# First scores of a windowed attention in blocks of 32 queries over 160 keys, with the mask added on TensorE

## What was changed

The first scores of a pair are no longer computed over all 256 keys of two blocks. For j > 0 each group of 32 queries (its own 32 output partitions) is multiplied with the 160 keys from the first that its first query sees to the last that its last query sees. The mask, which concerns only the first and the last 32 of the 160, is added by a matmul for each group (the negated identity times a table of large numbers, for both heads at once). For j = 0 one matmul adds the causal mask for both heads. VectorE takes the maxima of both heads with one reduction straight from PSUM; the masked copy in SBUF is gone. The order of the steps is the same.

```diff
+        G = 32
+        WIN = P + G
-        masked = sb("masked", [P, 4, 2, 2 * P], BF16)
+        def s1_ps(j, i):
+            lo = (3 + i % 2) * BANK
+            keys = WIN if j > 0 else P
+            return psum[:, lo:lo + 2 * keys].rearrange("p (h k) -> p h k", h=2)
...
                 wait(pe, s_m, n - 1)
-                keys = P * blocks(j)
-                dst = psum[:, (3 + i % 2) * BANK:(3 + i % 2) * BANK + 2 * keys].rearrange("p (h k) -> p h k", h=2)
-                for hh in range(2):
-                    h = 2 * i + hh
-                    last = mm(dst[:, hh, :], qT[:, j % 2, h * P:(h + 1) * P], kT[:, 0, (j + 1) * P - keys:(j + 1) * P])
+                dst = s1_ps(j, i)
+                if j == 0:
+                    mm(dst, w["nidentb"][:, :], w["causalb"][:, :].unsqueeze(1).broadcast_to([P, 2, P]), True, False)
+                    for hh in range(2):
+                        h = 2 * i + hh
+                        last = mm(dst[:, hh, :], qT[:, 0, h * P:(h + 1) * P], kT[:, 0, 0:P], False, True)
+                else:
+                    edges = dst.rearrange("p h (m c) -> p h m c", c=G)[:, :, 0:WIN // G:WIN // G - 1, :]
+                    for g in range(P // G):
+                        r = slice(g * G, (g + 1) * G)
+                        mm(edges[r], w["nidentb"][:, r], w["edgeb"][:, :, :].unsqueeze(1).broadcast_to([P, 2, 2, G]),
+                           True, False)
+                    for hh in range(2):
+                        for g in range(P // G):
+                            r = slice(g * G, (g + 1) * G)
+                            q0 = (2 * i + hh) * P + g * G
+                            k0 = (j - 1) * P + g * G
+                            last = mm(dst[r, hh, :], qT[:, j % 2, q0:q0 + G], kT[:, 0, k0:k0 + WIN], False, True)
                 last.then_inc(s_S1, 1)
...
                 dve.wait_ge(s_S1, n + 1)
                 if i == 0:
                     wait(dve, s_ST, n - NP)
-                apart(dve, passed_dve)
-                keys = P * blocks(j)
-                for hh in range(2):
-                    lo = (3 + i % 2) * BANK + hh * keys
-                    last = dve.tensor_tensor_reduce(masked[:, i % 4, hh, 0:keys], psum[:, lo:lo + keys],
-                                                    w["wmask"][:, 2 * P - keys:2 * P], 1.0, TAKEN, ALU.add, ALU.max,
-                                                    mb[:, j % 2, 2 * i + hh:2 * i + hh + 1])
-                last.then_inc(s_m, 1)
+                dve.tensor_reduce(mb[:, j % 2, 2 * i:2 * i + 2], s1_ps(j, i), AX, ALU.max).then_inc(s_m, 1)
...
-        "wmask": np.where((k <= q) & (q - k <= P), 0.0, NEG).astype(np.float32),
+        "future": np.where(k <= q, 0.0, -NEG).astype(np.float32),
+        "edge": np.where(np.stack([c >= r, c <= r], axis=1), 0.0, -NEG).astype(np.float32),
```

More of the change, by code:

```diff
@@ L1610 @@
 SHAPES = {
-    "ident": (P, [P]), "causal": (P, [P]), "wmask": (P, [2 * P]), "cos_t": (P, [NT, D]), "sin_t": (P, [NT, D // 2]),
+    "ident": (P, [P]), "causal": (P, [P]), "future": (P, [P]), "edge": (P, [2, 32]), "cos_t": (P, [NT, D]), "sin_t": (P, [NT, D // 2]),
     "nsin_t": (P, [NT, D // 2]), "iota8": (P, [NE]), "iota_row": (B, [S]), "mhalf": (P, [QK]),
@@ L1638, in tower @@
         w["identh"] = sb("identh", [P, P], F16)
+        w["causalb"] = sb("causalb", [P, P], BF16)
+        w["edgeb"] = sb("edgeb", [P, 2, 32], BF16)
         w["kscale"] = sb("kscale", [P, D])
@@ L1678, in _ @@
                 dve.tensor_copy(w["identh"][:, :], w["ident"][:, :])
+                dve.tensor_copy(w["causalb"][:, :], w["future"][:, :])
+                dve.tensor_copy(w["edgeb"][:, :, :], w["edge"][:, :, :])
                 dve.scalar_tensor_tensor(w["kscale"][:, :], w["qnw"][:, :], float(D) ** -0.5, w["knw"][:, :],
@@ L1710, in layouts @@
     sin = np.sin(theta).astype(np.float32).reshape(NT, P, D // 2).transpose(1, 0, 2)
-    q, k = np.arange(P)[:, None], np.arange(2 * P)[None, :] - P
+    q, k = np.arange(P)[:, None], np.arange(P)[None, :]
+    r, c = q % 32, np.arange(32)[None, :]
     b2p = np.zeros((NT, NE, NT, D), np.float32)
```

## What the kernel has to compute

```python
q = _rmsnorm(_rope(q), q_norm_w)
k = _rmsnorm(_rope(k), k_norm_w)
rows = jnp.arange(Tx)[:, None]
cols = jnp.arange(Tx)[None, :]
mask = (cols <= rows) & (rows - cols <= WINDOW)        # WINDOW = 128
scores = jnp.einsum('bqgtd,bqgsd->bqgts', q, k) * scale
scores = jnp.where(mask[None, None, None], scores, NEG)
attn = jax.nn.softmax(scores, axis=-1)
out = jnp.einsum('bqgts,bqgsd->bqgtd', attn, v)
```

## Where the time went without the edit

| | before |
|---|---|
| time, median of 2 runs | 3947.62 us (3928.78 to 3966.47) |
| time of the profiled execution | 3887.84 us |
| its span | 3885.9 us |
| TensorE matmul (PE) busy | 3070.7 us, 79% |
| TensorE weight load (PEld) busy | 2464.5 us, 63% |
| VectorE (DVE) busy | 3052.3 us, 79% |
| ScalarE (ACT) busy | 1676.7 us, 43% |
| GpSimd (POOL) busy | 1805.6 us, 46% |
| masked maxima (L1228), x2048 | 710.4 us |
| first scores (psum<-kT,qT), x2048 | 385.2 us |

### Profiler output for the unedited kernel

How to read it: one execution, slowest core, us unless ns; L and a number is a source line. 1 busy time by engine, 2 the same in 40 slices (tenths; PEclk the granted TensorE clock), 3 DMA queues, 4 the chain that set the end, 5 groups by cost and what they waited for, 6 DMA issues and landing times. The chain is left out here.

```text
span 3885.9 us, 138114 instructions
## 1 busy us (share of the span) xinstructions
PE 3070.7 (79%) x50550; PEld 2464.5 (63%) x50550; DVE 3052.3 (79%) x10065; ACT 1676.7 (43%) x3268; POOL 1805.6 (46%) x3140
## 2 busy tenths in 40 slices
PE   4888888888858887887788888878788788788761
PEld 3666666666637776776677767766677677667540
DVE  3666666666668888888888888888888988888677
ACT  1444444444434444444444444444444444444440
POOL 2444444444345555555555455555554555555330
PEclk9999999999979999999999999999999999999885
DMA  1000000000000000000000000000000000000001
GB/s 33 2 0 0 0 0 0 0 0 0 1 1 2 3 3 3 3 3 3 3 3 3 3 3 3 3 3 3 3 3 3 3 3 3 3 3 2 1 0 44
DMA packets 30022, 15.19 MB, mean 4 GB/s; under 512 B 27438, under 2 KB 28622, under 8 KB 29486
## 3 DMA queue, kind: packets, MB, share of 16 engines
q1 hardware_dynamic: 25390, 7.51, 0.8%
q0 software_dynamic: 4096, 0.27, 0.2%
HBM read 3.51 MB, written 4.26 MB: 2 GB/s over the span
## 5 line engine op out<-in xcount | busy, mean ns | idle before, releaser
L1105 ACT ACTIVATE prob<-psum 128x512 f32<-128x512 f32 (+1 forms) x1024 | 556.0, 551 | 963.2 <-PE psum L921 957.0
L897 POOL TENSOR_SCALAR_AFFINE_SELECT prob<-prob 128x256 f32<-128x256 f32 x1024 | 448.3, 441 | 1069.6 <-ACT prob L1105 1069.1
L1228 DVE CUSTOM_DVE_ANT_0 masked<-psum,c_wmask 128x256 bf16<-128x256 f32 (+1 forms) x2048 | 710.4, 384 | 145.3 <-PE psum L921 136.3
L921 PE MATMUL psum<-qT,kT 128*128 128x128 f16 x7168 | 702.5, 226 | 0.0
L921 PEld LDWEIGHTS psum<-qT,kT 128*128 128x128 f16 x7168 | 578.6, 102 | 32.5
L88 PE MATMUL psum<-vv,prob 128*64 128x65 f32 x14336 | 573.6, 234 | 16.3 <-POOL prob L897 10.0
L88 PEld LDWEIGHTS psum<-vv,prob 128*64 128x64 f32 x14336 | 497.0, 146 | 81.3 <-POOL prob L897 14.3
L921 PE MATMUL psum<-nidentb,mb 128*128 128x256 bf16 (+1 forms) x2048 | 542.5, 270 | 0.0
L890 POOL TENSOR_TENSOR ss<-ss,c_mhalf 128x6 f32<-128x6 f32 (+1 forms) x384 | 528.5, 1377 | 10.7
L921 PE MATMUL psum<-kT,qT 128*128 128x256 f16 (+1 forms) x2048 | 385.2, 272 | 147.7 <-issue 102.3
L1011 PE MATMUL psum<-c_ident,o 128*128 128x128 f32 x1024 | 163.0, 310 | 255.3 <-DVE rb L1175 254.5
(11 more groups left out here) (224 smaller groups left out, 6484.0 us busy)
## 6 DMA issues: line engine op xcount, KB each, us to landing
out<-hid SPq DMA_DIRECT2D x8, 512.0 KB, 4.3
gath<-in_turns,idx POOLq DMA_INDIRECT x128
c_w1e<-in_w1e SPq DMA_DIRECT2D x1, 512.0 KB
c_wq<-in_wq SPq DMA_DIRECT2D x1, 512.0 KB
idx<-in_ids SPq DMA_DIRECT2D x32, 2.0 KB, 1.6
router_weights<-wrow SPq DMA_DIRECT2D x32, 2.0 KB
c_qw<-in_qw SPq DMA_DIRECT2D x1, 256.0 KB
c_ew<-in_ew SPq DMA_DIRECT2D x1, 256.0 KB
```

The lines of the kernel that those rows point to most:

```text
L897: last = pool.affine_select(out=p[:, :, 0, :], in_=p[:, :, 0, :], compare_op=ALU.is_ge, fill=0.0, base=0, pattern=[[0, 2], [1, P]], channe ...
L921: return pe.matmul(out, lhsT, rhs, start=start, stop=stop, skip_group_check=True)
L1105: act.activation(prob[:, i % NPROB, :, 0:blocks(j), :], src[:, :, 0:blocks(j), :], ACT.Exp).then_inc(s_e, 1)
L1228: last = dve.tensor_tensor_reduce(masked[:, i % 4, hh, 0:keys], psum[:, lo:lo + keys], w["wmask"][:, 2 * P - keys:2 * P], 1.0, TAKEN, ALU. ...
```

## On the chip

Faster: a run takes 3.4% less time than it did.

| | before | after |
|---|---|---|
| time, median | 3947.62 us, 2 runs (3928.78 to 3966.47) | 3790.94 us, 2 runs (3788.26 to 3793.62) |
| time of the profiled execution | 3887.84 us | 3788.26 us |
| its span, mean granted clock of TensorE | 3885.9 us, 0.938 | 3786.2 us, 0.955 |
| VectorE busy | 3052.3 us | 2809.3 us |
| TensorE matmul busy | 3070.7 us | 3149.4 us |

The change is faster: ratio 0.9662, 95% interval 0.9572 to 0.9753. The kernel before scatters. In those 13 runs time follows the granted clock: the shortest had 0.936, the longest 0.920. The profiled execution of the kernel before was the fastest of all, at 0.938, so the two profiles lie only 100 us apart.

The account below looks back on a forecast made before the run. VectorE was taken to set the pace before, TensorE to be fuller after. VectorE saves 235 us, TensorE gains 115 and 25; half the saving, about 115 us, was to reach the end: 3832 us, range 3730 to 3975.

Parts of the forecast that it names:

- Removed from VectorE: Second attention, maxima: one reduction, 0.41 us against 0.69, saves 215 us over 768 pairs, perhaps 20 over 256 first-tile pairs.
- Added to TensorE: Second attention, first scores: twelve small matmuls take 0.38 us against 0.23, adding 115 us, plus about 25 us for masks.
- the masks of the first tiles: Mask matmuls in the first tiles of the second attention: about 25 us more work for TensorE.
- Half of VectorE's saving of 235 us at the end, 115 us: Whole kernel: of 235 us saved on VectorE, about 115 us was expected to shorten the final time.
- TensorE's wait of 103 us in 1000: Output transposes, two-key-block tiles: TensorE waits 103 us in 1000 behind the rotation, read as VectorE setting the pace.
- The slack: Second attention: TensorE's 477 us of idle time takes in the added matmuls, though part stands before tiles VectorE waits for.
- The fuller engine: Second attention: TensorE near 2160 us of busy time, VectorE near 1940 us, so TensorE becomes the fuller engine.
- The other side: Without overlap twelve small matmuls take 0.8 us, TensorE gains over 400 us, time 4130 us; slower by over 2%: 0.16.

Follow-up runs that it names:

- those 13 runs: Further runs of the unchanged kernel before, made beside the follow-up experiments: median 3928.47 us (3896.75 to 3955.03).
- VectorE's part alone: Kernel before with one reduction over the last 160 columns of both heads, 320 in all, first scores unchanged, mask left out: 3723.84 us, ratio 0.948.

## Review

### Why the prediction was right in direction and size, and where a step failed

The prediction was 3832 us (3730 to 3975), faster with a chance of 0.60; 3790.94 us was measured.

**The main cause** is that VectorE's maxima became shorter: with one reduction for both heads alone, TensorE's scores as before and no mask, the kernel takes 3723.84 us, 205 us less than before; with the new scores on TensorE alone nothing is gained (3933.92 us). Of the 137 us that the whole change gains against 13 later runs of the kernel before (median 3928.47 us), the smaller part is work and the larger part came through TensorE's clock. The work: sequences with the same 3 us at half clock take 75.96 us before and 74.64 us after the change, 42 us over 32 sequences. The clock: in the kernel before, TensorE waits 2.3 to 2.7 us for VectorE's rotation once in most tiles (97 waits of this kind in the profile, 2.4 us on average), and after 45 of the 97 it fell to its half clock of 1.2 GHz; VectorE then waited for it in turn. After the change the rotation ends earlier against TensorE's work: 31 such waits are left, of 2.1 us, ten of them followed by half clock, and the 95 others average 0.4 us. The shorter maxima alone already bring the long waits down to 34, of 2.2 us. The half-clock time in 30 sequences fell from about 245 to about 135 us. That the clock is a cause and not a companion was shown by the kernel before with 32 idle matmuls put into the wait: VectorE's work was the same, and the time fell from 3928 to 3828 us, 100 us. These 100 and the 42 at like clock add up to the 137 closely. Between the two profiles, where the one before was of its fastest execution, the same sum is 59 and 42 against 100 us.

**Removed from VectorE.** The prediction counted 0.41 us for the new reduction against 0.69 us and 235 us in all. Right: 0.40 us, and the maxima's busy time fell from 710.4 to 475.2 us, 235 us.

**Added to TensorE.** It counted 0.15 us a pair and 115 us, with 25 us more for the masks of the first tiles. The first is too dear: 0.31 us against 0.23 us, so 0.08 us a pair, about 60 us in 768 pairs. The masks of the first tiles are right: 0.11 us in each of 256 pairs, 28 us. It had priced each small matmul at the 32 ns between two 64-column ones in float32; the twelve run at 26 ns each.

**Half of VectorE's saving of 235 us at the end, 115 us.** The sum came close, 137 us against the 13 later runs and 157 us against the first two, but not for the reason given; that is luck. This step failed: it read TensorE's wait of 103 us in 1000 only as a sign of who sets the pace and as slack that takes in the new matmuls, with no price of its own. The wait had one, the half clock behind it, and the sum had no term for that: about 95 us of the 137. Without the clock the forecast of 115 us would have been far too high. Among sequences with about 3 us at half clock, VectorE's part alone brings them from 75.96 to 72.03 us, about 126 us over 32, and the new scores on TensorE take back 2.6 us of it (74.64 us), about 84 us: net 42 us, where the prediction had 115. The slack took in next to nothing: these 84 us are nearly all of the 88 (60 and 28) that were added to TensorE.

**The fuller engine.** It forecast about 2160 us of TensorE's busy time against 1940 us of VectorE's in the second attention; 2104 and 1925 us were read, so TensorE is the fuller one. With VectorE's shorter maxima alone, and TensorE's scores as before, the kernel took 3723.84 us, 67 us less than the change; with TensorE's new scores alone it took 3933.92 us, as long as before. So the same extra TensorE work costs 67 us behind a short VectorE and is not hidden there, while behind the long one its price of 1.2 to 1.4 us a sequence, 40 to 45 us over 32 (read from few sequences), was made good by fewer falls of the clock (granted clock 0.936 to 0.944 instead of 0.920 to 0.936).

**The other side.** The prediction said that the small matmuls might not overlap: 0.8 us for twelve and 4130 us. They overlap: 0.31 us, and still 0.33 us when the three matmuls of a group of 32 queries follow each other, which made the kernel only 20 us slower than the change. The Trainium skill ("TensorE: Matmul & The Clock Gate", Part 3) says that matmuls in different column groups of the array run at once; the trace agrees, as 160 columns would need about 70 ns each at the pace of the 256-column matmuls (0.115 us), and the twelve go at 26 ns each. That they overlap nearly as well group by group is measured and not explained.

### What to carry to other kernels

Read the granted clock behind each long wait of TensorE. A wait that seems free because another engine sets the pace can cost time afterwards, and a change that shortens it can win more than stretches at the same clock show (here 137 against 42 us). Where a kernel's runs scatter and the granted clock scatters with them, compare like stretches (here sequences with the same half-clock time) before explaining a difference by work, and try idle matmuls in the wait as a cheap test.

After a saving on the engine that sets the pace, what was added on the other one can be paid nearly in full, as here (84 of 88 us at like clock). In whole runs the reduction for both heads without the mask was worth 205 us, and the narrow masked scores that make it exact took back 67.

### What the runs showed of the hardware

- The fall of the clock does not hang on the wait's length alone: with the same kind of wait, 2.70 us at 2016 us was not followed by it and 2.29 us at 2215 us was. In the profiles of the five kernels besides the one with idle matmuls, such waits under 1.3 us were followed by half clock in none of 334 cases, those of 1.3 to 1.9 us in none of 68, and those of 1.9 us and more in 101 of 227. What decides in a single case the runs do not show.
- The scatter of the kernel before goes with the clock: its 13 runs spread by 1.5% (3896.75 to 3955.03 us, clock 0.936 to 0.920), the four with idle matmuls by 0.2% (3825.35 to 3834.12 us, clock 0.954 to 0.950).
- Twelve matmuls with 32-column weights, four of 128 moving columns and eight of 160, take 0.31 us, 26 ns each, going round the four groups, and 0.33 us group by group.
- A maximum over 2 x 160 float32 columns from PSUM holds VectorE for 0.40 us, where two masked maxima of 256 columns held it 0.69 us.
